# Transposition by four plain 32-column matmuls instead of one transposing matmul, and new shares for the sums

**Trace summary.** One profiled execution on the slowest core, in us unless ns is written; L12 is line 12 of the kernel. 1 busy time (PEld: TensorE's weight loads), 2 busy tenths in 40 slices (PEclk: granted clock), 3 DMA queues, 4 the chain that ended last, 5 costly groups with the idle time before them and its releaser, 6 DMA issues.

```text
span 610.6 us, 13745 instructions
## 1 busy us (share of the span) xinstructions
PE 583.9 (96%) x3732; PEld 288.5 (47%) x3732; DVE 503.5 (82%) x502; ACT 552.2 (90%) x4355; POOL 417.8 (68%) x438
## 2 busy tenths in 40 slices
PE   0789999999999999999999999998999999999998
PEld 0335555556555655556336544443443433333346
DVE  0368989999999899989884699988899999998941
ACT  1079999999999999999989999998999999999943
POOL 6777777777778778887788789888787862125000
PEclk9789999999999999999999999999999999999999
DMA  3342443438452434531522102225122302200000
GB/s 71 98 137 71 133 148 111 158 107 279 120 181 72 135 114 131 178 118 24 188 64 63 27 15 64 64 76 172 43 85 86 97 19 79 86 2 0 3 0 1
DMA packets 22719, 55.24 MB, mean 90 GB/s; under 512 B 7761, under 2 KB 9169, under 8 KB 20722
## 3 DMA queue, kind: packets, MB, share of 16 engines
q1 hardware_dynamic: 12402, 43.86, 20.7%
q0 software_dynamic: 10240, 10.51, 8.6%
HBM read 54.33 MB, written 0.00 MB: 89 GB/s over the span
## 4 chain that ended last, share of the span: by engine, by line
PE 88%; POOL 6%; issue 2%; DMA 2%; ACT 2%; DVE 1%; DVEq 0%; ACTq 0%
PE uacc L1051 28%; PE uacc L1061 26%; PE zacc L1074 16%; PE side L1099 6%; PE side L1033 4%; PE uacc L1055 3%; POOL emb L856 2%; POOL prod L867 2%; POOL staged L856 2%; PE side L1104 1%; PE uacc L1099 1%; PE uacc L1104 1%; ACT prod L887 1%; DVE prod L956 1%; DMA staged<-in_tbl,idx 1%
## 5 line engine op out<-in xcount | busy, mean ns | idle before, releaser
L887 ACT ACTIVATE prod<-prod 128x64 f32<-128x64 f32 x2128 | 508.6, 248 | 2.6 <-DVE prod L956 2.6
L887 ACT ACTIVATION_READ_ACCUMULATOR prod<-prod 128x1 f32 x2128 | 414.5, 195 | 0.0
L956 DVE TENSOR_TENSOR prod<-uacc,xt 128x1024 f32<-128x1024 f32 (+1 forms) x216 | 238.4, 1118 | 46.3 <-PE uacc L1061 42.9
L956 DVE TENSOR_TENSOR prod<-uacc,emb 128x1024 f32<-128x1024 f32 x204 | 244.9, 1216 | 27.8 <-PE uacc L1051 26.1
L1051 PE MATMUL uacc<-w_sb,xt 64*128 64x512 f32 x816 | 210.5, 608 | 2.4 <-ACT xt L878 2.1
L1061 PE MATMUL uacc<-xt,w_sb 64*128 64x256 f32 (+1 forms) x1112 | 188.5, 452 | 1.9 <-ACT xt L878 1.7
L856 POOL DMA_INDIRECT emb<-in_tbl,idx x160 | 151.3, 946 | 48.8 <-issue 44.6
L856 POOL DMA_INDIRECT staged<-in_tbl,idx x160 | 151.4, 946 | 44.1 <-issue 41.3
L867 POOL TENSOR_TENSOR prod<-prod 128x512 f32<-128x512 f32 (+1 forms) x114 | 114.8, 1009 | 50.9 <-DVE prod L956 45.6
L1061 PEld LDWEIGHTS uacc<-xt,w_sb 64*128 64x128 f32 x1112 | 102.2, 189 | 78.6 <-issue 47.4
L1074 PE MATMUL zacc<-prod,pick 128*32 128x256 f32 (+1 forms) x1232 | 110.9, 447 | 1.3 <-DVE prod L956 1.3
(11 more groups left out here) (33 smaller groups left out, 96.3 us busy)
## 6 DMA issues: line engine op xcount, KB each, us to landing
w_sb<-in_weights SPq DMA_DIRECT2D x6, 1152.0 KB, 5.3
w_sb<-in_weights SPq DMA_DIRECT2D x6, 1024.0 KB, 4.8
w_sb<-in_weights SPq DMA_DIRECT2D x6, 896.0 KB, 5.0
w_sb<-in_weights SPq DMA_DIRECT2D x6, 768.0 KB, 4.0
w_sb<-in_weights SPq DMA_DIRECT2D x6, 640.0 KB, 3.8
w_sb<-in_weights SPq DMA_DIRECT2D x3, 1280.0 KB, 5.6
w_sb<-in_w SPq DMA_DIRECT2D x2, 1792.0 KB, 9.8
w_sb<-in_weights SPq DMA_DIRECT2D x6, 512.0 KB, 5.9
```

Source lines behind the costliest of these rows:

```text
L887: last = act.activation(pv[:, j * D:(j + 1) * D], pv[:, j * D:(j + 1) * D], ACT.Copy, accum_out=zv[:, j:j + 1])
L956: dve.tensor_tensor(v, u_in, e, ALU.mult).then_inc(prod_ready, 1)
```

**Old kernel.**

| | before |
|---|---|
| median of 3 runs | 613.85 us (613.12 to 614.45) |
| the profiled execution | 612.48 us, span 610.6 us |
| TensorE busy | 583.9 us (96%) |
| ScalarE busy | 552.2 us (90%) |
| VectorE busy | 503.5 us (82%) |
| GpSimd busy | 417.8 us (68%) |
| chain that ended last | PE 88%, POOL 6% |

**Reference program.**

```python
e = stack([tbl_f[ids[:, f]] for f in range(40)], axis=1)   # 1024 x 40 x 64
i_idx, j_idx = np.triu_indices(40, k=1)                    # 780 pairs
viW = einsum('bpd,pde->bpe', e[:, i_idx], W)               # W: 780 x 64 x 64
z = einsum('bpe,bpe->bp', viW, e[:, j_idx])
h = concatenate([z, dense_ctx], axis=1)                    # 1024 x 796
h = maximum(h @ W_top1 + b_top1, 0.0)                      # 512
h = maximum(h @ W_top2 + b_top2, 0.0)                      # 256
y = h @ W_top3
```

**Modification.** Each 128 x 128 transposition becomes four plain fp32 matmuls, each with 32 columns of the gathered tile as the stationary matrix and the identity as the moving one, into four groups of 32 partitions. The rehearsal counts it under the shape "cols" of the sums, at 250 ns instead of 107, and lets a group be transposed ahead when TensorE is in that shape. The shares of the sums, the threshold for the second halving, the number of pairs in one ScalarE step and the least number of sums in a stretch are other ones.

```diff
--- before.py
+++ after.py
@@ -18,7 +18,7 @@
 TURN_SLOTS = 3
 SUM_BANKS = 1
 PRODUCT_SLOTS = 15
-SCALAR_PAIRS = 4
+SCALAR_PAIRS = 8
 W_COLUMNS = 5120
 W_LOADS = 8
 STAGED_TILES = 24
@@ -26,7 +26,7 @@
 FIELD_TILES = 6
 GROUP = 32
 BLOCKS_FROM = ((4, 14), (4, 8, 19))
-FEW = 2
+FEW = 1
 RUN = 7
 
 UNITS_AHEAD = 2
@@ -35,17 +35,18 @@
 LATE_STAGE = 10
 LAST_BY_VECTOR = 6
 LAST_ROWS_BY = 0.4
+TURNING = 250
 LAG = 10
 MLP_PACE = 0.6
 GATHER_SLACK = 6000
 PACE = 1.1
 
-QUOTA = ({"scalar": 0.86, "gpsimd": 0.00, "vector": 0.14},
-         {"scalar": 0.72, "gpsimd": 0.28, "vector": 0.00},
+QUOTA = ({"scalar": 0.90, "gpsimd": 0.04, "vector": 0.06},
+         {"scalar": 0.76, "gpsimd": 0.24, "vector": 0.00},
          {"scalar": 0.70, "gpsimd": 0.30, "vector": 0.00},
          {"scalar": 0.70, "gpsimd": 0.30, "vector": 0.00})
 BACKLOG = {"scalar": 22937, "gpsimd": 6112, "vector": 9662}
-HALVE_TWICE = 0.4
+HALVE_TWICE = 1.0
 
 
 def width_of(k, D):
@@ -481,8 +482,8 @@
                     self.region_ends(s) is None or have(("product", self.region_ends(s))))
 
             def transpose():
-                return run("full", ("transpose", s), 107 * (k1 - k0) * self.tiles_of(p), 200)
-            if can_transpose and (early <= 1 or mode[0] == "full"):
+                return run("cols", ("transpose", s), TURNING * (k1 - k0) * self.tiles_of(p), 200)
+            if can_transpose and (early <= 1 or mode[0] == "cols"):
                 return transpose()
             u = todo["unit"]
             unit_ok = u < len(units) and turn_free() and have(("x_copy", self.group_of[self.stage_of[u]]),
@@ -585,7 +586,7 @@
                 self.order[e].append(step)
                 kind, n = step[:2]
                 if e == "tensor":
-                    mode[0] = {"unit": "rows", "sum": "cols"}.get(kind, "full")
+                    mode[0] = {"unit": "rows", "sum": "cols", "transpose": "cols"}.get(kind, "full")
                 if kind in todo:
                     todo[kind] += 1
                 if kind == "unit" or (kind == "mlp" and n >= self.late_tasks):
@@ -1030,9 +1031,10 @@
                         pe.wait_ge(gathered[p][k], 32 * tiles)
                         for t in range(tiles):
                             at = ((k - k0) * tiles + t) * P
-                            last = pe.matmul(acc(kind, n)[:, 0, at:at + P],
-                                             gathered_into(p, k, PASSES[p][0] + t), ident[:, :],
-                                             start=(at == 0), stop=(at == (k1 - k0) * tiles * P - P), is_transpose=True)
+                            for c in range(0, P, GROUP):
+                                last = pe.matmul(acc(kind, n)[c:c + GROUP, 0, at:at + P],
+                                                 gathered_into(p, k, PASSES[p][0] + t)[:, c:c + GROUP], ident[:, :],
+                                                 start=True, stop=True)
                     last.then_inc(x_transposed, 1)
                 elif kind == "unit":
                     unit = units[n]
```

**Estimate beforehand.** The prediction took TensorE to bound the kernel, with little room on ScalarE and VectorE: 613.85 us + 4.5 for the transpositions' new form - 2 for shares and fewer waits gave about 616 us, range 606 to 632.

**Effect.** Change in run time: +3.5%.

The changed kernel takes 635.67 us (median of 4 runs, 635.24 to 636.09) against 613.49 us in the same series of the kernel before: a ratio of 1.0353, 95% interval 1.0338 to 1.0368, so 22 us slower. The experiments further down were timed in two later series, in which the kernel before took 614.4 us (the first four) and 614.1 us (the last two); each ratio and each difference from the kernel before is taken from that.

What follows compares the result with a forecast made beforehand.

Steps and rivals of the forecast that it cites:

- TensorE bounds the kernel; what it is given it passes on: Between 60 and 120 us TensorE is busy for all 60 us; the chain that ended last is TensorE for 88%.
- A pair costs 0.5 us and four cost 1.0 as plain matmuls beside sums: On TensorE inside a stretch of sums: each transposition estimated at 0.25 us, so two cost 0.5 and four 1.0.
- Against that, a pair had cost 0.57 us with its edges and four had cost 0.8, so the merged form adds about 4.5 us: Over TensorE's 160 transpositions: 20 pairs at -0.07 us each and 30 fours at +0.2, about +4.5 us.
- The shares give 2 us back: VectorE loses some final reductions, GpSimd takes some, and earlier transpositions leave fewer waits for copies: 2 us gained.
- The merged stretches also save edges of the sums: Strongest counter-case: fewer edges on TensorE, VectorE relieved, engines waiting less for each other, ending at 607 us; faster given 0.33.
- The rival, matmuls this small go no faster a record than sums of 256 columns, 657 us: On TensorE: fours cost 2.0 us and pairs 1.0, +45 us, near 657; no chance of its own, slower overall 0.50.

**Why the prediction was wrong.**

The change made the kernel 22 us slower, 635.7 us for 613.5; 616 was forecast, with 632 as the upper bound. The main cause is that TensorE, which bounds the kernel and is busy for 59.8 of 60 us in mid-kernel, spends 169.0 us instead of 140.6 in its stretches of sums and transpositions. Worked out from the order of its instructions and its rate of 0.43 us for 256 columns, those 28.4 us are +17.2 for 160 transpositions that take 0.215 us each in place of half that, and +16.0 because the sums fill fewer of the four column groups (about 7 by their own order, about 9 by transpositions that stand between them). What is left, -4.8, I put down to edges between shapes, of which there are fewer. The total is measured; the split is worked out. By changes, the new form with the order that goes with it costs 16.9 us (forecast: 4.5) and the new shares and thresholds on top of it 4.4 (forecast: 2 gained). The units take 5.3 us less; why is not shown, and with the transposing matmuls put back into the same order they still take 2.5 less than before (381.8 for 384.3).

- *TensorE bounds the kernel; what it is given it passes on.* Right. With 28.4 us more in the sums and transpositions and 5.3 less in the units the span grew by 22.9; and VectorE, with about the same work as before (501.2 us busy for 503.5), waits longer for TensorE's units (55.4 and 41.6 us for 42.9 and 26.1).
- *A pair costs 0.5 us and four cost 1.0 as plain matmuls beside sums.* Nearly: 0.44 and 0.88 us were measured. With the old order kept and only the form changed, the kernel took 627.2 us (+13), since outside a stretch of sums the edges stay: a pair then took 0.57 us for 0.37 and a group of four 1.01 for 0.59, with the unit ahead still drawn out from 0.86 to 0.96.
- *Against that, a pair had cost 0.57 us with its edges and four had cost 0.8, so the merged form adds about 4.5 us.* This step failed, and by more than any other. With the new form and the order that goes with it, but every share and threshold put back, the kernel took 631.3 us, 16.9 more than the 614.4 of the kernel before. Sums and transpositions then take 16.7 us more (157.3 for 140.6): by the same working 17.2 for the columns and 5.1 for sums that fill fewer column groups, less 5.6 for edges. The prediction had priced the form without its edges at 14.9 us, near the 17.2, and credited some 10 us for edges (0.2 at each of 50 groups); little more than half of that came back, and what the merged order does to the sums was not in the sum at all. In the full new order the form makes next to no difference: with the old transposing matmuls it gives 635.4 us (21 more than the kernel before), with the new form 635.7.
- *The shares give 2 us back.* This step failed in its sign. In the changed kernel they cost 4.4 us (635.7 for 631.3 without them), and put alone on the kernel before, 15.0 (629.4 for 614.4). I priced the quotas, and did not price the one number beside them that lets the sums of a single unit open a stretch. Alone it costs 12.1 us (626.2 for 614.1); set back in the changed kernel it gives 5.2 (630.5), while quotas and the rest then move less than 1. In the third pass one unit has two sums of 512 columns: alone they take 0.98 us, and the four sums of two units take 0.99. Stretches of a single unit's sums rose from 8 to 49 when that number alone was changed.
- *The merged stretches also save edges of the sums* (the way to a faster kernel). There are 117 stretches of sums and transpositions for 132, so 15 edges fewer and not some 49: what the 49 stretches of transpositions gave up, new stretches of sums took. With that one number set back there are 92, 40 fewer, but by the working above the sums then need 97.3 us at the least for 91.8, and nearly all of that comes from the transpositions: a group of them occupies all four column groups in the midst of sums that would have paired. The kernel still takes 630.5 us.
- *The rival, matmuls this small go no faster a record than sums of 256 columns, 657 us.* Refuted: 16 records in 0.44 us are 27 ns a record, half of what the sums' records take (24 in 1.41 us, 59 ns).

The two parts don't add: form alone +13, the new order (shares included) with the old form +21, both +22. In the old order the form pays its doubled columns and keeps its edges; in the new one it pays the columns and drops the edges that a transposing matmul between sums has on both sides (194 stretches with the transposing matmuls, 117 with the plain ones). The Trainium skill, TensorEngine Tiling (Array Packing), section Tiling Modes, says that a change of the tiling mode, not of the tile alone, drains TensorE; the trace agrees: the stretch ahead of a pair of transpositions is drawn out by 0.1 us (0.96 for 0.86), and the one behind takes 1.93 us for 1.72, of which I put half down to this edge and half to the next. The same page, in Restrictions and Gotchas, has column tiling and the fp32 transpose mode exclude each other, which is why a transposition that is to share the sums' shape has to be a plain matmul; no run here tried them together.

What stays open: which rule of the rehearsal (the walk at build time that fixes the order) would keep the sums paired and still merge the transpositions. None was tried.

**What to carry to other kernels.**

When TensorE runs four column groups side by side, price a stretch by its fullest group, not by its columns: here two matmuls in two groups took 0.98 us and four in four groups 0.99, and what decides is how many independent ones stand together. A change that comes with a new threshold of the scheduler is two changes; count the stretches and how full they are in both orders before pricing the instruction, and run the threshold alone. Merging a small operation into another's shape saves its edges only if the merged stretches don't become more, or emptier.

**What was unexpected of the hardware.**

Plain fp32 matmuls of 32 stationary and 128 moving columns, four abreast, keep up a rate of 27 ns a record (16 in 0.44 us) though each weight load shows 110 ns and each record 273 ns. The 16 loads alone would take 1.76 us one after another, so they run beside each other and under the matmuls. The edge from a unit to another shape draws the unit out by the same 0.1 us (0.96 for 0.86) whether it leads to a transposing matmul or to plain ones of 32 columns.
